# Swapping two TensorE blocks of twelve matmuls inside the attention loop: a query projection moves two units later, an output projection two units earlier

## The chip, the cores and the metric

The kernel runs on one core of a Trainium2 chip. The metric is the device time of one launch in microseconds. The engines are named as in the profile: PE (TensorE matmul), PEld (its weight load), DVE (VectorE), ACT (ScalarE), POOL (GpSimd), and SP (SyncE, which here only issues DMAs).

## The reference, cut to what matters

Two transformer-like layers on x of shape (4, 256, 256), fp32. The change lies in the attention of the second layer:

```python
qkv = einsum('bsh,oh->bso', xn, w_qkv).reshape(b, s, 32 + 2 * 4, 64)
q, k, v = qkv[:, :, :32], qkv[:, :, 32:36], qkv[:, :, 36:]
q, k = rope(q), rope(k)                      # rotate halves of the 64 columns
k, v = repeat(k, 8, axis=2), repeat(v, 8, axis=2)
scores = einsum('bqhd,bkhd->bhqk', q, k) * 64 ** -0.5
attn = softmax(where(causal, scores, lowest))
out = einsum('bhqk,bkhd->bqhd', attn, v).reshape(b, s, 32 * 64)
return einsum('bso,ho->bsh', out, w_o)
```

The first layer, and the feed-forward part of the second one, come before this loop and are not touched.

## The kernel before, in words

fp32 values are split in a high part (fp32r) and a rest, and each product is three matmuls (high by high, rest by high, high by rest).

The attention loop has 16 iterations `it` = (batch b, key/value head g), four iterations to a batch. An iteration has 8 query heads and 256 queries, cut into 6 units u (128 queries by 2 heads and 256 keys, or by 4 heads and 128 keys), so that there are 96 units n = 6 it + u. Each engine runs its own list, unit by unit:

- PE (lines 1304 to 1316), in unit n: `scores(n)` (L1243 and the mask L1246), `prob_T(n-2)`, four transposes (L966), in u = 4, 5, 0 and 2 a group of probabilities by values (`heads_out`, L1280; 12 or 6 matmuls; groups 0 and 1 are of the own iteration, groups 2 and 3 in u = 0 and 2 of the one before), then `fill(...)`, then `project_out`.
- `fill` projects a block of the future: `("q", it, half)` is four query heads, `("k", b)` the keys and `("v", b)` the values of a batch. Each is 12 matmuls (L1152; L1166 for v) into bank 6. Before it writes, it waits until the block before it has been copied out.
- `project_out(it-1, half)` (L1298) is 12 matmuls that multiply two head pairs of the iteration before by w_o. Half 1 waits for `o_done` of group 3, which DVE gives in `heads_lo`, in unit u = 2.
- ACT: `probs_T` (L566), `probs` (exponentials, L556), `heads_hi` (L571), and last `copies` (L492), which copies a filled q or k block into `raw`.
- DVE: `maxima` (L904), `normalise` of unit n-1 (L914, L918), `probs_lo` of n-2 (L924), `heads_lo` (L930), `values` for a v block (L865, L867), and `add_out` (L936) once for each batch.
- POOL rotates each q and k block in five operations (L629, L631, L639, L640, L641); L631 needs `turned`.
- SP, for block m in the order of `BLOCKS`: `turn_halves(m+1)` (four DMAs raw to turned, L368/L369, as soon as raw is there), and then `place_heads(m)` (four DMAs split to qT, L387, or eight to kT, L390, as soon as POOL has made the block). So a block is placed after the next one has been copied to `raw`, turned halves and all. PE waits for the placed block at u = 0 (half 0, and keys at g = 0) and at u = 3 (half 1).

Before the change q(it+2, 0) is filled at u = 3, q(it+1, 1) at u = 0, k(b+1) at u = 4 of g = 1, and v(b+1) at u = 4 of g = 2.

Of the kernel before, what the change touches and what calls it, by code (L numbers as in the profile page):

```python
# [18 lines left out]
HKV = 4  # L19
# [11 lines left out]
ITS = B * HKV  # L31
UNITS = 6
# [49 lines left out]
def build(nc, seq, w_qkv0, w_out0, pm, w_ffn0, bias0, w_qkv1, w_o1, w_fc, w_proj, vec, const, out):  # L82
    with ExitStack() as ctx:
# [138 lines left out]
        def of_batch(it):  # L222

            return it // HKV, it % HKV

        def fills_at(it, u):

            b, g = of_batch(it)
            if u == 3 and it + 2 < ITS:
                return [("q", it + 2, 0)]  # L230
            if u == 0 and it + 1 < ITS:
                return [("q", it + 1, 1)]
            if u == 4 and g == 1 and b + 1 < B:
                return [("k", b + 1)]
            if u == 4 and g == 2 and b + 1 < B:
                return [("v", b + 1)]
            return []
# [49 lines left out]
        def group_at(n):  # L287

            it, u = n // UNITS, n % UNITS
            if u not in GROUP_AT:  # L290
                return None
            back, i = GROUP_AT[u]
            return (it + back, i) if 0 <= it + back < ITS else None
# [366 lines left out]
        def _(dve):  # L660
# [198 lines left out]
            def values(b):  # L859

                if b == 0:
                    dve.wait_ge(v_zero, 2)
                val = filled_by(dve, ("v", b))[:, :].rearrange("p (c g d) -> p c g d", c=2, g=HKV)
                hi, lo = (v_blocks(b % 2)[:, :, :, w, 1, :].rearrange("p g c d -> p c g d") for w in range(2))
                dve.tensor_copy(hi, val).then_inc(v_hi, 1)  # L865
                dve.wait_ge(v_hi, b + 1)
                dve.tensor_tensor(lo, val, hi.bitcast(F32), ALU.subtract).then_inc(v_done, 1)  # L867

            def new_values(fills):
                for what, *which in fills:  # L870
                    if what == "v":
                        values(*which)
# [28 lines left out]
            def maxima(n):  # L901
                dve.wait_ge(s_full, n + 1)
                _, heads, _, _ = unit_heads(n % UNITS)
                dve.tensor_reduce(neg_max[n // UNITS % 2][:, unit_columns(n % UNITS)],  # L904
                                  bank[n % 2][:, :].rearrange("p (h k) -> p h k", h=heads),
                                  AX.X, ALU.max, negate=True).then_inc(s_max, 1)

            def normalise(n):

                dve.wait_ge(s_exp, n + 1)  # L910
                _, heads, _, wide = unit_heads(n % UNITS)
                own = unit_columns(n % UNITS)
                par = n // UNITS % 2
                dve.reciprocal(rsum[par][:, own], sums[par][:, own]).then_inc(rs_done, 1)  # L914
                dve.wait_ge(rs_done, n + 1)
                share = rsum[par][:, own].rearrange("p (h k) -> p h k", k=1).to_broadcast([P, heads, wide])
                a = prob[n % 3][:, :].rearrange("p (h k) -> p h k", h=heads)
                dve.tensor_tensor(a, a, share, ALU.mult).then_inc(s_norm, 1)  # L918

            def probs_lo(n):  # L920

                dve.wait_ge(t_hi, n + 1)
                hi, lo = (w[:, n % 4, :] for w in probT)
                dve.tensor_tensor(lo, bank[2 + n % 2][:, :], hi.bitcast(F32), ALU.subtract).then_inc(t_lo, 1)  # L924

            def heads_lo(it, i):

                dve.wait_ge(o_hi, it * 4 + i + 1)
                hi, lo = group_place(it, i)
                dve.tensor_tensor(lo, group_bank(i), hi.bitcast(F32), ALU.subtract).then_inc(o_done, 1)  # L930

            def add_out(b):

                dve.wait_ge(out_full, b + 1)
                dst = x[:, b, :, :]
                dve.tensor_tensor(dst, dst, bank[BANK_OUT][:, :].rearrange("p (e n) -> p e n", e=2), ALU.add).then_inc(out_added, 1)  # L936

            for n in range(N_UNITS + 3):
                if n % (HKV * UNITS) == UNITS and n > HKV * UNITS:
                    add_out(n // (HKV * UNITS) - 1)  # L940
                if n < N_UNITS:
                    maxima(n)
                if 1 <= n < N_UNITS + 1:
                    normalise(n - 1)
                if 2 <= n < N_UNITS + 2:
                    probs_lo(n - 2)
                if group_at(n):
                    heads_lo(*group_at(n))
                if n < N_UNITS:
                    new_values(fills_at(n // UNITS, n % UNITS))  # L950
            add_out(B - 1)


        @block.tensor
        def _(pe):
# [215 lines left out]
            def fill(fills):  # L1171
                for f in fills:
                    if f[0] == "q":
                        b, g = of_batch(f[1])
                        project_heads(f, b, HG * DH * g + 4 * DH * f[2])
                    elif f[0] == "k":
                        project_heads(f, f[1], H * DH)
                    else:
                        project_values(f, f[1])
# [48 lines left out]
            def scores(n):  # L1228
                it, u = n // UNITS, n % UNITS
                b, g = of_batch(it)  # L1230
                if u == 0 or u == 3:
                    has_landed(pe, BLOCK["q", it, u // 3])
                if u == 0 and g == 0:
                    has_landed(pe, BLOCK["k", b])
                if n >= 2:
                    pe.wait_ge(s_exp, n - 1)
                elif n == 0:
                    pe.wait_ge(f_gelu, TILES)
                ps = bank[n % 2]
                c, heads, h, keys = unit_heads(u)  # L1240
                for j in range(heads):
                    for s in range(2):
                        pe.matmul(ps[:, keys * j:keys * j + keys], qT[it % 2][:, h + j, P * c:P * c + P], kT[b % 2][:, g, s, 0:keys],  # L1243
                                  start=j == 0 and s == 0, stop=False, skip_group_check=True)
                diag = ps[:, :].rearrange("p (h k) -> p h k", h=heads)[:, :, P * c:P * c + P]
                pe.matmul(diag, ident_b[:, :], mask_b[:, 0:heads, :], start=False, stop=True,  # L1246
                          skip_group_check=True).then_inc(s_full, 1)

            def prob_T(n):
                pe.wait_ge(s_norm, n + 1)  # L1250
                if n >= 2:
                    pe.wait_ge(t_lo, n - 1)
                transposes(bank[2 + n % 2], [prob[n % 3][:, P * j:P * j + P] for j in range(4)]).then_inc(t_full, 1)
# [30 lines left out]
            def project_out(it, half):  # L1284

                b, g = of_batch(it)
                pe.wait_ge(o_done, it * 4 + 2 + 2 * half)
                if g == 0 and half == 0:
                    if b == 0:
                        pe.wait_ge(f_add, TILES)  # L1290
                    else:
                        pe.wait_ge(out_added, b)
                for e in range(2):
                    for s, w in W:
                        for j in (2 * half, 2 * half + 1):
                            first = g == 0 and half == 0 and e == 0 and (s, w) == (0, 0) and j == 0
                            final = g == HKV - 1 and half == 1 and e == 1 and (s, w) == (0, 1) and j == 3
                            ins = pe.matmul(bank[BANK_OUT][:, DIM * e:DIM * e + DIM], oT[it % 2][s][:, j, e:e + 2 * P - 1:2],  # L1298
                                            woT[w][:, 4 * g + j, :], start=first, stop=final, skip_group_check=True)
                if g == HKV - 1 and half == 1:  # L1300
                    ins.then_inc(out_full, 1)

            pe.wait_ge(const_done, 1)
            for n in range(N_UNITS + 3):
                it, u = n // UNITS, n % UNITS
                if n < N_UNITS:
                    scores(n)
                if 2 <= n < N_UNITS + 2:
                    prob_T(n - 2)
                if group_at(n):  # L1310
                    heads_out(*group_at(n))
                if n < N_UNITS:
                    fill(fills_at(it, u))
                if it and u in (1, 5):
                    project_out(it - 1, u // 5)
            project_out(ITS - 1, 1)


# [23 lines left out]
```

## Time and profile before

| | us |
|---|---|
| median of 3 runs (lowest, highest) | 424.53 (424.29, 425.26) |
| the profiled execution's own time | 424.29 |
| its span, first to last instruction | 422.5 |
| PE busy | 389.1 (92%) |
| DVE busy | 356.6 (84%) |
| POOL busy | 283.2 (67%) |
| ACT busy | 263.4 (62%) |
| attention loop, first scores to the end | 122.6 to 422.5 |

The chain of waits starts at the last instruction and goes back to what released each step. An engine that stands in it sets the pace there. A timeline row gives start, duration, engine, line, operation, output and input, and in square brackets how long the engine had been idle and what released it.

### The profile page before, as it was taken

The page shows a single profiled execution, that of the slowest core. Times are in us where ns is not written, and L with a number is a line of the kernel's source. Part 1 is how long each engine was busy: PE and PEld are TensorE (multiplying, and loading weights), DVE is VectorE, ACT ScalarE, POOL GpSimd, SP SyncE. Part 2 cuts the span into 40 slices and gives each one's busy share as a digit, 9 for nine tenths or more (in the row PEclk, how much of TensorE's full clock was granted, in tenths as well). Part 3 has the DMA queues.
Part 4 walks back from the last instruction along what each step waited for, and adds up shares of the span by engine and source line. Part 5 has one row for each costly group of instructions (what it writes and reads, how often), then busy time and mean ns, then how long its engine had stood idle before and what let it go on. Part 6 is the DMA issues. An engine that isn't in the chain of part 4 may idle for free.

```text
span 422.5 us, 8674 instructions
## 1 busy us (share of the span) xinstructions
PE 389.1 (92%) x3002; PEld 359.5 (85%) x3002; DVE 356.6 (84%) x696; ACT 263.4 (62%) x818; POOL 283.2 (67%) x206
## 2 busy tenths in 40 slices
PE   3869776899978999999999999999999999999996
PEld 2456765699977899998999999999999999998985
DVE  3758799887738999999888998988799998887983
ACT  3360337877536676676757667776766767677771
POOL 6300142014979989999778999997899997779100
PEclk9988999999998999999999999999999999999999
DMA  7993050001445344553344455334446533443200
GB/s 223 378 348 102 0 200 1 2 1 40 112 110 122 94 102 114 137 126 76 81 95 101 115 136 150 78 93 98 96 104 148 140 77 88 97 99 93 77 2 25
DMA packets 39437, 45.20 MB, mean 107 GB/s; under 512 B 5601, under 2 KB 31970, under 8 KB 39138
## 3 DMA queue, kind: packets, MB, share of 16 engines
q1 hardware_dynamic: 39248, 44.65, 40.7%
q8 instruction: 24, 0.39, 0.4%
q14 instruction: 19, 0.16, 0.1%
q10 hardware_dynamic: 146, 0.00, 0.0%
HBM read 13.18 MB, written 1.05 MB: 34 GB/s over the span
## 4 chain that ended last, share of the span: by engine, by line
PE 60%; DVE 26%; ACT 4%; POOL 3%; DMA 2%; issue 2%; SPq 1%; POOLq 0%; ACTq 0%
PE bank L1280 12%; PE bank L966 10%; DVE prob L918 9%; PE bank L1243 9%; PE bank L1298 9%; PE bank L1152 9%; DVE neg_max L904 4%; DVE probT_lo L924 3%; PE bank L1246 2%; PE bank L1024 2%; DMA wq<-in_L_attn_w_qkv_dram 2%; PE bank L1116 2%; PE bank L1093 2%; PE bank L984 2%; DVE oT_lo L930 1%
## 5 line engine op out<-in xcount | busy, mean ns | idle before, releaser
L918 DVE TENSOR_TENSOR prob<-prob,rsum 128x512 f32<-128x512 f32 x96 | 110.7, 1154 | 3.3
L556 ACT ACTIVATE prob<-bank,neg_max 128x256 f32<-128x256 f32 (+1 forms) x256 | 104.5, 421 | 8.4 <-DVE neg_max L904 8.0
L566 ACT ACTIVATE probT_hi<-bank 128x512 fp32r<-128x512 f32 x96 | 57.4, 598 | 74.2 <-PE bank L966 73.9
L904 DVE TENSOR_REDUCE neg_max<-bank 128x2 f32<-128x512 f32 (+1 forms) x96 | 65.5, 682 | 19.1 <-PE bank L1246 19.0
L1280 PE MATMUL bank<-probT_hi,v 128*128 128x256 f32 x384 | 77.1, 297 | 0.0
L1243 PE MATMUL bank<-kT,qT 128*128 128x256 f32 (+1 forms) x512 | 73.6, 276 | 2.3 <-issue 1.6
L631 POOL TENSOR_TENSOR rope_b<-turned,cst 128x512 f32<-128x512 f32 x36 | 52.7, 1463 | 25.8 <-DMA turned<-raw 25.7
L1243 PEld LDWEIGHTS bank<-kT,qT 128*128 128x128 f32 x512 | 66.8, 192 | 2.7 <-issue 1.7
L924 DVE TENSOR_TENSOR probT_lo<-bank,probT_hi 128x512 fp32r<-128x512 f32 x96 | 65.2, 679 | 0.4 <-ACT probT_hi L566 0.4
L966 PE MATMUL bank<-cst,prob 128*128 128x128 f32 x384 | 59.1, 277 | 4.8 <-DVE prob L918 4.6
L1280 PEld LDWEIGHTS bank<-probT_hi,v 128*128 128x128 f32 x384 | 58.7, 190 | 4.4 <-DVE probT_lo L924 3.6
L629 POOL TENSOR_TENSOR rope_a<-raw,cst 128x512 f32<-128x512 f32 x36 | 55.7, 1547 | 0.0
L640 POOL TENSOR_TENSOR rope_a<-rope_a,rope_b 128x512 f32<-128x512 f32 x36 | 55.0, 1527 | 0.0
L1280 PE MATMUL bank<-probT_lo,v 128*128 128x256 f32 x192 | 54.1, 282 | 0.0
L966 PEld LDWEIGHTS bank<-cst,prob 128*128 128x128 f32 x384 | 44.9, 141 | 9.7 <-DVE prob L918 7.0
L556 ACT ACTIVATION_READ_ACCUMULATOR prob<-bank,neg_max 128x1 f32 x256 | 52.6, 205 | 0.0
L639 POOL TENSOR_TENSOR split_hi<-rope_a,rope_b 128x512 fp32r<-128x512 f32 x36 | 50.7, 1407 | 2.8
L641 POOL TENSOR_TENSOR split_lo<-rope_a,split_hi 128x512 fp32r<-128x512 f32 x36 | 50.1, 1392 | 2.8
L602 POOL TENSOR_TENSOR tok<-tok,neg_half 128x4 f32<-128x4 f32 (+1 forms) x6 | 7.6, 1271 | 46.1 <-DVE tok L671 39.0
L1280 PEld LDWEIGHTS bank<-probT_lo,v 128*128 128x128 f32 x192 | 36.3, 189 | 0.0
L930 DVE TENSOR_TENSOR oT_lo<-bank,oT_hi 128x256 fp32r<-128x256 f32 x64 | 26.5, 414 | 8.6 <-ACT oT_hi L571 8.4
L1152 PE MATMUL bank<-xT_hi,qkvT_hi 128*128 128x256 f32 x144 | 30.7, 295 | 0.0
(171 smaller groups left out, 788.3 us busy)
## 6 DMA issues: line engine op xcount, KB each, us to landing
turned<-raw SPq DMA_DIRECT2D x144, 64.0 KB, 2.0
qT<-split_hi SPq DMA_DIRECT2D x64, 128.0 KB, 2.4
qT<-split_lo SPq DMA_DIRECT2D x64, 128.0 KB, 2.4
nat_qkv<-in_L_attn_w_qkv_dram SPq DMA_DIRECT2D x1, 2560.0 KB, 23.1
wq<-in_L_attn_w_qkv_dram SPq DMA_DIRECT2D x4, 512.0 KB, 8.4
wout<-in_L_attn_w_out_dram SPq DMA_DIRECT2D x1, 2048.0 KB, 15.1
nat_o<-in_L_attn_w_o_dram SPq DMA_DIRECT2D x1, 2048.0 KB, 8.5
kT<-split_hi SPq DMA_DIRECT2D x16, 128.0 KB, 2.4
```

The lines of the kernel that those rows point to most:

```text
L556: ins = nc.scalar.activation(prob[n % 3][:, wide * j:wide * j + wide], bank[n % 2][:, wide * j:wide * j + wide], ACT.Exp, bias=neg_max[it ...
L566: nc.scalar.activation(probT[0][:, n % 4, :], bank[2 + n % 2][:, :], ACT.Copy).then_inc(t_hi, 1)
L629: pool.tensor_tensor(a, whole, cos, ALU.mult)
L631: own_done(pool.tensor_tensor(z, half, sin, ALU.mult))
L640: own_done(pool.tensor_tensor(a, a, z, ALU.add))
L904: dve.tensor_reduce(neg_max[n // UNITS % 2][:, unit_columns(n % UNITS)], bank[n % 2][:, :].rearrange("p (h k) -> p h k", h=heads), AX.X, A ...
L918: dve.tensor_tensor(a, a, share, ALU.mult).then_inc(s_norm, 1)
L924: dve.tensor_tensor(lo, bank[2 + n % 2][:, :], hi.bitcast(F32), ALU.subtract).then_inc(t_lo, 1)
L966: ins = pe.transpose(ps[:, P * j:P * j + P], a, ident)
L1152: ins = pe.matmul(bank[place][:, SEQ * j:SEQ * j + SEQ], qkvT[w][:, k, at:at + P], xT[s][:, k, SEQ * b:SEQ * b + SEQ], start=i == 0, stop= ...
L1243: pe.matmul(ps[:, keys * j:keys * j + keys], qT[it % 2][:, h + j, P * c:P * c + P], kT[b % 2][:, g, s, 0:keys], start=j == 0 and s == 0, s ...
L1280: ins = pe.matmul(group_bank(i), v[b % 2][:, DH * z:DH * z + P], p, start=m == 0, stop=m == last)
```

## The change

Three edits. The fill of q(it+2, 0) goes from u = 3 to u = 5 (the list `FILL`, and with it the order of the blocks on ACT, POOL and SP, follows: in iterations with g = 1 the block k(b+1) of u = 4 now comes ahead of q(it+2, 0)). The second half of the output projection goes from u = 5 to u = 3. `add_out` goes from the start of unit 24 b + 6 to the end of unit 24 b + 5.

```diff
         def fills_at(it, u):
-            if u == 3 and it + 2 < ITS:
+            if u == 5 and it + 2 < ITS:
                 return [("q", it + 2, 0)]
...
             for n in range(N_UNITS + 3):
-                if n % (HKV * UNITS) == UNITS and n > HKV * UNITS:
-                    add_out(n // (HKV * UNITS) - 1)
                 if n < N_UNITS:
                     maxima(n)
...
                     new_values(fills_at(n // UNITS, n % UNITS))
+                if n % (HKV * UNITS) == UNITS - 1 and n >= HKV * UNITS:
+                    add_out(n // (HKV * UNITS) - 1)
             add_out(B - 1)
...
                     fill(fills_at(it, u))
-                if it and u in (1, 5):
-                    project_out(it - 1, u // 5)
+                if it and u in (1, 3):
+                    project_out(it - 1, u // 3)
             project_out(ITS - 1, 1)
```

## Rows read from the trace of the kernel before

**Rows 1.** The page, chain that ended last, share of the span by engine.
```profile
PE 60%; DVE 26%; ACT 4%; POOL 3%; DMA 2%; issue 2%; SPq 1%; POOLq 0%; ACTq 0%
```
**Rows 2.** Chain in order of time: first scores of iterations 2, 4, ..., 14 (start, us, what).
```profile
158.76 0.47 PE bank L1243 x4
...
196.78 0.47 PE bank L1243 x4
...
233.03 0.47 PE bank L1243 x4
...
269.67 0.47 PE bank L1243 x4
...
305.78 0.47 PE bank L1243 x4
...
343.88 0.47 PE bank L1243 x4
...
379.00 0.47 PE bank L1243 x4
```
**Rows 3.** Chain, iteration 4: the fill at u = 3, group 1 at u = 5.
```profile
207.04 1.43 PE bank L1152 x12
...
212.04 0.92 PE bank L1280 x6
```
**Rows 4.** Timeline, iteration 4, u = 2 and 3: group 3, and PE reaching the fill.
```profile
206.00 0.40 ACT L571 ACTIVATE oT_hi<-bank 128x256 fp32r<-128x256 f32 x1
...
206.43 0.42 DVE L930 TENSOR_TENSOR oT_lo<-bank,oT_hi 128x256 fp32r<-128x256 f32 x1 [0.65 <-ACT oT_hi L571]
...
206.77 0.30 PEld L1152 LDWEIGHTS bank<-xT_hi,qkvT_hi 128*128 128x128 f32 x2
```
**Rows 5.** Timeline, iteration 4: DVE's normalise beside POOL, idle and busy.
```profile
200.14 0.60 ACT L492 ACTIVATE raw<-bank 128x512 f32<-128x512 f32 x1 [0.19 <-PE bank L1152]
...
204.50 0.69 DVE L918 TENSOR_TENSOR prob<-prob,rsum 128x512 f32<-128x512 f32 x1
...
204.69 1.64 POOL L631 TENSOR_TENSOR rope_b<-turned,cst 128x512 f32<-128x512 f32 x1 [2.32 <-DMA turned<-raw]
...
209.91 1.41 DVE L918 TENSOR_TENSOR prob<-prob,rsum 128x512 f32<-128x512 f32 x1
```
**Rows 6.** Busy time by stretch, iteration 6: length, PE, PEld, DVE, ACT, POOL.
```profile
233.00:252.00 19.00, 19.00 (x161) 18.43 (x160) 18.43 (x30) 12.25 (x44) 18.61 (x14) 1.00 0.52 123
```
**Rows 7.** Chain, the fill at u = 3 of iteration 0; busy time there, last PEclk, DMA, GB/s.
```profile
131.34 2.56 PE bank L1152 x12
...
131.00:134.00 3.00, 3.00 (x16) 3.00 (x15) 2.14 (x4) 2.05 (x10) 3.00 (x3) 0.50 0.19 44
```
**Rows 8.** Timeline, units 4 and 6: a wait of DVE, a wait of PE.
```profile
134.66 0.69 DVE L904 TENSOR_REDUCE neg_max<-bank 128x2 f32<-128x512 f32 x1 [1.48 <-PE bank L1246]
...
139.98 0.65 PE L966 MATMUL bank<-cst,prob 128*128 128x128 f32 x4 [0.87 <-DVE prob L918]
```
**Rows 9.** Timeline: an issue of SP, k(2) copied, a POOL block, scores of unit 42.
```profile
220.93 0.65 SPq L387 DMA_DIRECT2D qT<-split_hi  x1
...
229.88 0.60 ACT L492 ACTIVATE raw<-bank 128x512 f32<-128x512 f32 x1 [1.05 <-PE bank L1152]
...
237.04 1.29 POOL L629 TENSOR_TENSOR rope_a<-raw,cst 128x512 f32<-128x512 f32 x1
...
244.41 1.73 POOL L629 TENSOR_TENSOR rope_a<-raw,cst 128x512 f32<-128x512 f32 x1
...
251.70 0.55 PEld L1243 LDWEIGHTS bank<-kT,qT 128*128 128x128 f32 x4
```
**Rows 10.** The page, DMA issues: KB and us from issue to landing.
```profile
turned<-raw SPq DMA_DIRECT2D x144, 64.0 KB, 2.0
...
qT<-split_lo SPq DMA_DIRECT2D x64, 128.0 KB, 2.4
```
**Rows 11.** Timeline, u = 4 of iteration 14: transposes without a chunk ahead.
```profile
390.40 0.66 PE L966 MATMUL bank<-cst,prob 128*128 128x128 f32 x4 [0.69 <-DVE prob L918]
```

## The prediction

> **What bounds the kernel now.** I read the chain of waits first. By engine it is 60% PE and 26% DVE [rows 1]: PE sets the pace of most of the loop, DVE of the rest, POOL and ACT hardly ever. In order of time the chain gives the start of every second iteration [rows 2]. Iterations 12 and 13, which have no k or v block, took 379.00 - 343.88 = 35.12 us, 17.56 each. A k or v block is one more chunk of 1.43 us [rows 3], so a pair with one should take 36.55. The pairs did 38.02 (2 and 3), 36.25 (4 and 5), 36.64 (6 and 7), 36.11 (8 and 9) and 38.10 (10 and 11). Two pairs are about 1.5 us over; the chain there is L904, L918 and L924, all DVE. So DVE costs some 3 us over PE's pace, and everything else is PE without a gap to speak of.
>
> Why DVE is at times the slower one shows in its longest operation. L918 takes 0.69 us where POOL is idle, at 204.50, and 1.41 where it starts while a POOL operation runs, at 209.91 [rows 5]. In iteration 6 POOL was busy 18.61 us of 19.00, DVE 18.43, and PE still 19.00 [rows 6]: with POOL never idle DVE just keeps up, or just doesn't.
>
> **The swap itself costs nothing on PE.** Both chunks are twelve matmuls of 128x256, 1.43 us. In iterations 1 to 13 each has both, before and after. `add_out` keeps its place in DVE's list: the end of unit 24 b + 5 and the start of 24 b + 6 are one point, with no v block in between. Before it waited for an output projection at the end of the same unit; now that is two units old, but DVE showed no wait there inside the loop, so 0 (bounds 0 to -0.3 for three of them, 0.1 each). The copy on ACT moves from u = 3 to u = 5, behind an idle stretch of ACT in either place (ACT is busy 62%): 0. What is left are five terms.
>
> **1. The new wait at u = 3, +1.0.** The output projection needs the rest part of group 3, made one unit earlier. It ended at 206.43 + 0.42 = 206.85; PE's first weight load of the chunk at this place was at 206.77 [rows 4]. With some 0.05 for the signal PE stands 0.11 us. The chain into it is ACT's four exponentials and L571, which PE's own transposes release, so it is the same in every iteration that PE paces. Nine of them (1, 4 to 9, 12, 13) make 1.0. In the four paced by DVE the lag is some 0.3, hidden by DVE being late anyway: what queues behind the waiting matmul is scores(u = 4), and DVE takes up its maxima only some 0.7 us after they are ready there. Bounds 0 (the wait at group 1 in u = 5, where L1280 took 0.92 for six matmuls and not the 0.71 of half of 1.43, shrinks by as much [rows 3]) and 2.5 (0.11 nine times and 0.35 four times).
>
> **2. The start, -0.9.** In iteration 0 nothing is projected out, so at u = 3 the fill simply goes. There it took 2.56 us, on the path, at a granted clock of 0.50 [rows 7], the lower of PE's two levels, 1.2 GHz, after PE had stood for most of 127 to 129 us, and DVE waited 1.48 for the scores behind it [rows 8]. At u = 5 it lies beside DVE, since PE stood 0.87 before the transposes at 139.98 [rows 8]. It then fills that gap and 0.5 us more: 1.43 - 0.87 = 0.56; and 1.48 - 0.56 = 0.9 gained. Bounds: 0 and -1.5.
>
> **3. The end, -0.8.** Iterations 14 and 15 have no fill. At u = 3 nothing stands between the transposes, and PE waits 0.69 for L918 at u = 4, in iteration 14 [rows 11] and the same in 15. The chunk of 1.43 that now goes there is 0.69 hidden, and is taken out of u = 5 whole: 2 x 0.69 = 1.4 gained at most. But scores(u = 4) come some 0.8 later, DVE and ACT must follow within the rest of the iteration, and POOL works about 3 us longer than before, which lengthens one or two L918 by 0.7. I take half and a bit, -0.8; bounds -1.4 and +0.4.
>
> **4. Late query blocks, +1.3.** This is the term that speaks most against the change. q(it+2, 0) was filled at the end of u = 3 and needed eight units later; now it has exactly six units, 17.5 us. Its way, with POOL free: from the copy's start to L631 4.55 us (200.14 to 204.69 [rows 5]), the rest of the block 244.41 - 237.04 = 7.37 less L629's 1.3, 6.05 [rows 9]; then three issues of SP by 0.65 until the last begins, and 2.4 to land [rows 9, 10]: 15.0 in all, slack 2.5. In steady running two blocks follow each other: the first ends 10.6 after its copy, the second 7.4 later, 18.0; the next copy comes at 17.5, and it anyway waits 4.55 for its turned halves. So no backlog, but POOL's idle time is one gap an iteration and not two.
>
> After a k block three blocks come within 6.5 us. For b = 1: q(6,0) copied at about 214.3, POOL done with it 224.9 and with q(6,1) 232.3; k(2), copied at 229.88 [rows 9], has its turned halves at 234.4 and is done at 240.5; q(7,0) is done 7.37 later, 247.9. SP has to place k first, eight issues of 0.65 = 5.2, until 245.7, then to turn q(7,1), four of about 0.6, until 248.2, and only then places q(7,0): last issue 250.2, landed 252.6. PE wants it for unit 42, 251.70 in the rows, or 251.9 with term 1: 0.7 late. Three such places (units 18, 42, 66). At 18 and 66 PE is late by DVE already, so that most of the 0.7 lies under the 1.5 that these pairs lose now; I take 0.3 each: 0.7 + 0.6 = 1.3. Bounds 0 (landing 0.9 earlier) and 6 (2 us late three times; single issues on SP took up to 2 us in place of 0.6).
>
> **5. DVE against POOL, +0.5.** POOL now works some 15 us without a break and then stands 2.5 us at u = 5 and 0. The nearest rows for such a stretch are iterations 6 and 7, 0.09 over PE's pace, and 2, 3, 10 and 11, 0.75 each over it [rows 2, 6]. The gap lets DVE catch up by one or two short L918 (0.7 each) an iteration. I go by the first for nine iterations, 0.05 each, and leave the other four as they are. Bounds -3.1 (those four lose nothing any more) and +6.8 (nine more at 0.75). The Trainium skill, page "SBUF — State Buffer", section "SBUF: two separate sides", says that a DVE operation with two SBUF inputs and a POOL operation that reads SBUF take a shared port pair as an exclusive lock for their whole length; the pair in rows 5 agrees. By that rule each L918 that meets POOL waits for the end of the running operation, so unbroken POOL work hits nearly every one; that is the slow rival below.
>
> **Sum.** 1.0 - 0.9 - 0.8 + 1.3 + 0.5 = +1.1. The profiled execution took 424.29, span 422.5 and 1.8 around it, which gives 425.4; that execution was 0.24 under the median, and on the median it is 425.6. I say 425.5. What a measurement here can tell from no change is about 0.2%, 0.85 us, so this lies near the border of "slower".
>
> **Rivals.**
> - DVE is relieved, faster. The long POOL gap resets the meeting of L918 and POOL, and the two DVE-paced pairs run at PE's pace: -3.1, and terms 1 to 3 give -0.7, blocks land in time: 420.7. For it: units before 42 and 18 with a gap run L918 at 0.69. Against: after a k block POOL has no gap for over 20 us, as before.
> - DVE becomes the bound (the lock, slower). It decides once a unit's L918 averages above what iteration 6 shows, some 1.35: then 0.75 an iteration, nine more iterations, +6.8, less 0.7 for terms 1 to 3, 430.6. For it: 38.02 and 38.10. Against: 36.64.
> - Query blocks late every iteration (slower). Slack 2.5 us is gone if POOL's and SP's way grows from 15.0 to over 17.5; one microsecond late in five or six iterations beside the three k places: +6, 429. For it: SP's issues of up to 2 us; POOL's operations grow from 1.3 to 1.7 beside DVE. Against: the next copy comes before POOL is through only by 0.5.
> - The swap does nothing in the loop: PE's pace is whole, start and end give -0.9 and -0.8, term 1 stands: 423.9.
>
> **Chances.** Forecast (425.0 to 426.6) 0.40; DVE relieved (420.5 to 423.6) 0.22; DVE the bound 0.12; blocks late 0.12; nothing 0.14. Faster: the relief, and 0.03 of "nothing": 0.25. Same: 0.11 of "nothing" and 0.19 of the forecast, 0.30. Slower: 0.21 of the forecast and the two slow rivals, 0.45. The range leaves out half of the slow rivals and the lowest part of the fast one: 421.4 to 429.5.
>
> **What would show it.** Term 1: waits of L1298 on L930 in about a dozen places, some 0.1 each; absent or above 0.3, it is wrong. Term 2: first scores of iteration 2 about 0.9 earlier, with no fill at half clock. Term 4: L1243 waits on a landing of qT at units 18, 42, 66, and only there. Term 5: iteration starts two apart at 35.3 or less for 12 and 13; 36 and more speaks for the lock. Term 3: the last two iterations 0.8 shorter in all. If pairs 2 and 3, 10 and 11 fall to 36.6, the fast rival holds.

## The result, and the profile after

The changed kernel took 432.08 us (median of 6 runs, 430.26 to 433.27), the kernel before on the same chip 425.42 (6 runs, 424.29 to 426.34): 1.0156 times as long, 95% interval 1.0124 to 1.0188. The forecast was 425.5 in a range of 421.4 to 429.5, "slower" the likeliest of the three signs. The sign came out; the size, 6.7 us instead of 1.1, lies outside the range.

The page of the changed kernel, its profiled execution at 432.42 us with a span of 430.6: the chain by engine, DVE's normalise, one of POOL's four-step operations.

```profile
POOL 41%; PE 25%; DVE 16%; issue 8%; ACT 3%; SPq 3%; DMA 2%; POOLq 0%; ACTq 0%
...
L918 DVE TENSOR_TENSOR prob<-prob,rsum 128x512 f32<-128x512 f32 x96 | 118.8, 1238 | 3.3
...
L631 POOL TENSOR_TENSOR rope_b<-turned,cst 128x512 f32<-128x512 f32 x36 | 51.6, 1434 | 34.5 <-DMA turned<-raw 34.5
```

Against [rows 1], 60% PE, the chain now runs through POOL and DVE. The chain names only one of several ways that end nearly together, so the shares say which engines are tight, not what each costs. L918 had a mean of 1154 ns before and has 1238 now. The waits of the changed kernel from 125 to 440 us (us in total, times, longest) say what PE's weight loads stood for:

```profile
PEld bank L966 <- DVE prob L918: 6.4, 9, 1.6
PEld bank L1243 <- DMA qT<-split_lo: 5.0, 4, 1.5
...
PEld bank L1298 <- DVE oT_lo L930: 3.4, 9, 1.1
```

The first was 7.0 in 11 places before. The second and third are the costs that terms 4 and 1 spoke of. One landing of the four is in iteration 0, where the kernel before has it too; the other three are units 18, 42 and 66. One of the nine L1298 waits (1.1) is the last projection's and was there before.

To see where the time sits I read in each iteration the start of the mask's weight load (PEld, L1246) that closes its first scores, and took the differences over pairs; those of before agree with [rows 2] to 0.01. Times in us; "loop" runs from the first of these loads to the end of DVE's last instruction (L936), which leaves out 3.0 us of the stretch from the first scores to the end of the span; "rest" is the profiled execution less the loop.

| kernel | median | 0, 1 | 2, 3 | 4, 5 | 6, 7 | 8, 9 | 10, 11 | 12, 13 | 14 to end | loop | rest |
|---|---|---|---|---|---|---|---|---|---|---|---|
| before | 425.42 | 35.91 | 38.02 | 36.25 | 36.64 | 36.12 | 38.09 | 35.12 | 40.76 | 296.91 | 127.4 |
| after | 432.08 | 35.02 | 38.20 | 37.01 | 38.08 | 37.04 | 38.60 | 36.08 | 42.40 | 302.43 | 130.0 |
| project at 3 only | 435.12 | 35.60 | 38.00 | 38.55 | 38.21 | 38.73 | 38.14 | 36.57 | 42.19 | 305.99 | 129.2 |
| fill at 5 only | 445.54 | 36.43 | 39.45 | 39.86 | 39.86 | 40.03 | 40.41 | 38.50 | 41.69 | 316.23 | 128.6 |
| short POOL, before | 420.52 | 32.56 | 36.61 | 36.27 | 36.78 | 36.25 | 36.27 | 35.26 | 40.20 | 290.20 | 129.2 |
| short POOL, after | 423.08 | 33.62 | 36.98 | 36.21 | 37.25 | 36.21 | 37.32 | 35.05 | 40.64 | 293.28 | 130.2 |
| exp in PSUM, before | 420.17 | 35.87 | 36.11 | 36.08 | 36.11 | 36.06 | 36.10 | 34.62 | 41.80 | 292.75 | 127.3 |
| the same again | 422.24 | 36.68 | 36.12 | 36.06 | 36.11 | 36.07 | 36.12 | 34.63 | 41.80 | 293.59 | 130.6 |
| exp in PSUM, after | 428.90 | 38.07 | 36.67 | 36.16 | 37.88 | 36.15 | 37.69 | 34.74 | 41.36 | 298.72 | 130.2 |
| old places at k | 427.79 | 34.98 | 37.31 | 36.94 | 37.10 | 36.09 | 37.83 | 36.72 | 41.37 | 298.34 | 129.3 |
| no wait at 3 | 431.25 | 35.03 | 37.48 | 37.76 | 38.74 | 36.76 | 39.04 | 36.04 | 42.27 | 303.12 | 127.5 |
| both cures | 424.31 | 37.95 | 36.19 | 36.12 | 36.33 | 36.11 | 36.20 | 34.67 | 41.34 | 294.91 | 130.9 |
| both, old start | 423.54 | 36.70 | 36.20 | 36.10 | 36.19 | 36.08 | 36.36 | 34.69 | 41.34 | 293.66 | 128.6 |

The last column is the same work in all rows but the two with the short POOL block, and yet goes from 127.3 to 130.9. So 2.6 of the 8.1 us between the two profiled executions (432.42 - 424.29) is not the loop, and the profiled execution of before was among the short ones in this. The granted clock from 27 to 77 us was 0.93 in it and 0.83 in that of the changed kernel, which may be a part of the 2.6. The loop itself lost 302.43 - 296.91 = 5.52; the medians are 6.7 apart, and where the other 1.1 lies is not shown. I compare loops, and the part from unit 12 (first scores of iteration 2) to the end, and medians only where several microseconds are at stake. "Both cures" was profiled in one of its slower executions; its row is used for the parts from unit 12 on, which are the same to 0.1 us in the run with the old start.

### The profile page after: what moved, and what is told of

The parts are those of the page before. It is cut to its first block, busy times and chain, and to the rows that moved or that the text cites. A ratio compares the mean times of both kernels' runs of the same rounds, so it can differ in the third digit from the quotient of the medians.

```text
span 430.6 us, 8658 instructions
## 1 busy us (share of the span) xinstructions
PE 394.0 (92%) x2986; PEld 362.4 (84%) x3002; DVE 364.1 (85%) x696; ACT 264.5 (61%) x818; POOL 280.4 (65%) x206
## 4 chain that ended last, share of the span: by engine, by line
POOL 41%; PE 25%; DVE 16%; issue 8%; ACT 3%; SPq 3%; DMA 2%; POOLq 0%; ACTq 0%
POOL rope_a L629 8%; POOL split_hi L639 8%; POOL rope_a L640 8%; POOL rope_b L631 8%; POOL split_lo L641 7%; PE bank L966 5%; DVE prob L918 5%; PE bank L1298 3%; PE bank L1280 3%; PE bank L1243 2%; PE bank L1152 2%; PE bank L1024 2%; DVE neg_max L904 2%; DMA wq<-in_L_attn_w_qkv_dram 2%; PE bank L1116 2%
## 5 line engine op out<-in xcount | busy, mean ns | idle before, releaser
L918 DVE TENSOR_TENSOR prob<-prob,rsum 128x512 f32<-128x512 f32 x96 | 118.8, 1238 | 3.3
L631 POOL TENSOR_TENSOR rope_b<-turned,cst 128x512 f32<-128x512 f32 x36 | 51.6, 1434 | 34.5 <-DMA turned<-raw 34.5
L966 PE MATMUL bank<-cst,prob 128*128 128x128 f32 x384 | 58.4, 275 | 5.8 <-DVE prob L918 4.6
L629 POOL TENSOR_TENSOR rope_a<-raw,cst 128x512 f32<-128x512 f32 x36 | 53.2, 1478 | 2.6 <-ACT raw L492 2.6
L639 POOL TENSOR_TENSOR split_hi<-rope_a,rope_b 128x512 fp32r<-128x512 f32 x36 | 52.1, 1447 | 2.7
L641 POOL TENSOR_TENSOR split_lo<-rope_a,split_hi 128x512 fp32r<-128x512 f32 x36 | 51.3, 1424 | 2.8
L640 POOL TENSOR_TENSOR rope_a<-rope_a,rope_b 128x512 f32<-128x512 f32 x36 | 53.0, 1472 | 0.0
L966 PEld LDWEIGHTS bank<-cst,prob 128*128 128x128 f32 x384 | 44.9, 141 | 8.9 <-DVE prob L918 6.4
L492 ACT ACTIVATE raw<-bank 128x512 f32<-128x512 f32 x36 | 21.5, 598 | 14.9 <-PE bank L1152 14.4
```

Of the source, the lines that this page charges most:

```text
L629: pool.tensor_tensor(a, whole, cos, ALU.mult)
L631: own_done(pool.tensor_tensor(z, half, sin, ALU.mult))
L639: pool.tensor_tensor(hi, a, z, ALU.add)
L640: own_done(pool.tensor_tensor(a, a, z, ALU.add))
L641: pool.tensor_tensor(lo, a, hi.bitcast(F32), ALU.subtract).then_inc(split_done, 1)
L966: ins = pe.transpose(ps[:, P * j:P * j + P], a, ident)
```

## The experiments

Two causes could be behind the loss: query blocks that land late (term 4) and L918 meeting POOL (term 5, and the rival of the lock). A third was the new wait (term 1).

**Each half of the swap alone.** On the kernel before, first only the output projection is moved, then only the fill:

```diff
-                if it and u in (1, 5):
-                    project_out(it - 1, u // 5)
+                if it and u in (1, 3):
+                    project_out(it - 1, u // 3)
```


> The kernel before with only the output projection moved: its half 1 goes from u = 5 to u = 3, where the fill stays ahead of it, so POOL gets its blocks as before. Theory A (the new fill time costs: DVE's L918 meets POOL in one long stretch, and blocks land late): the blocks keep their times, so this is within 1 us of before, and the start gains nothing. Theory B (the projection's place costs: it waits for group 3 of the unit before, and upsets the order of PE and DVE): 4 to 7 us slower than before, as the changed kernel. Loop pairs of iterations by A stay at 35.1 (12 and 13); by B they go to 36.

```diff
-            if u == 3 and it + 2 < ITS:
+            if u == 5 and it + 2 < ITS:
```


> The kernel before with only the fill of q(it+2, 0) moved to u = 5, where the output projection stays behind it: two chunks at u = 5, none at u = 3. Theory A: as slow as the changed kernel, 5 to 7 us over before, with waits of scores on a landing of 1.2 to 1.5 us at units 18, 42 and 66. Theory B: within 1 us of before, perhaps 1 us faster by the start.

Measured: 435.12 (1.0191 [1.0122, 1.026]) and 445.54 (1.0456 [1.0403, 1.0508]), against 426.1 for before on that chip. The loop of each half is longer than that of the whole (305.99 and 316.23 against 302.43); by the medians this is clear for the fill alone, while the interval of the projection alone overlaps that of the whole. Neither size was foreseen, and the landing waits expected of the second at units 18, 42 and 66 did not come: its one landing wait is that of iteration 0. The waits of the two, same columns as above, 125 to 440 us, the projection first:

```profile
PEld bank L966 <- DVE prob L918: 16.3, 19, 1.6
```
```profile
PEld bank L966 <- DVE prob L918: 27.0, 26, 2.0
```

PE's transposes wait for L918 6.4 us in the changed kernel, 16.3 and 27.0 here. A chunk of 1.43 us [rows 3] between the scores of a unit and the next transposes is what covers DVE's softmax. With both chunks in one unit another unit is bare, and PE stands there, although it has the same matmuls in all. These stalls come in every iteration from 1 to 14, nearly all at one place: with the projection moved at u = 0, behind the u = 5 that lost it, and with the fill moved at u = 4, behind the bare u = 3. One of each (timeline of the one and of the other; L966 are the transposes):

```profile
180.35 0.69 DVE L918 TENSOR_TENSOR prob<-prob,rsum 128x512 f32<-128x512 f32 x1
...
181.10 0.42 PEld L966 LDWEIGHTS bank<-cst,prob 128*128 128x128 f32 x4 [0.74 <-DVE prob L918]
181.10 0.66 PE L966 MATMUL bank<-cst,prob 128*128 128x128 f32 x4 [0.56 <-DVE prob L918]
```
```profile
192.50 0.66 PE L966 MATMUL bank<-cst,prob 128*128 128x128 f32 x4 [0.80 <-DVE prob L918]
```

L918 took its shortest time in the first, 0.69, and PE's weights still waited 0.74. So "the swap itself costs nothing on PE" holds only because it is a swap.

**POOL's work shortened.** The add L640 goes and the subtraction L641 becomes a memset, so a block holds POOL three operations of its kind and a memset instead of five; the rest part of q and k is zero. On before and on after:

```diff
-                pool.tensor_tensor(hi, a, z, ALU.add)
-                own_done(pool.tensor_tensor(a, a, z, ALU.add))
-                pool.tensor_tensor(lo, a, hi.bitcast(F32), ALU.subtract).then_inc(split_done, 1)
+                own_done(pool.tensor_tensor(hi, a, z, ALU.add))
+                pool.memset(lo.bitcast(F32), 0.0).then_inc(split_done, 1)
```


> The kernel before with a POOL block of three operations of two SBUF inputs and one memset, in place of five operations: the rest part of the rotated q and k is set to zero and not computed. Theory A: the two pairs of iterations paced by DVE (38.0 and 38.1 us) go to PE's 36.6, so 3 us faster than before, 421 to 422; L918 near 0.9 us in the mean in place of 1.15. Theory B: no change, within 1 us of before.

> The changed kernel with the same short POOL block (the rest part of the rotated q and k is set to zero and not computed). Theory A: the cost of the change goes: no landing is waited for at units 18, 42 and 66, L918 is short, and against the kernel before with the short block it is within 1.5 us (the wait at u = 3 adds 1 to 2, the start gives 0.9). Theory B: it stays 5 to 7 us behind the kernel before with the short block.

Measured: 420.52 (0.9889 [0.9822, 0.9955]) and 423.08 (0.9931 [0.9895, 0.9968]). The difference that the change makes shrinks from 6.7 to 2.6 us, and both are faster than before. 2.6 is more than the 1.5 that the expectation allowed if both causes were gone. L918's mean is 948 and 984 ns. The page of the first, chain by engine:

```profile
PE 81%; DVE 9%; ACT 4%; DMA 2%; SPq 2%; issue 1%; ACTq 0%
```

PE has 81% where [rows 1] has 60%. POOL is in both causes, though: it lengthens L918 and it is on the way of every block. So this pair shows POOL's part, not which cause. What is left of the change sits mostly in the start (1.1) and in the pairs 6, 7 and 10, 11 (0.5 and 1.1 us over the row above it), and none of it in 4, 5 and 8, 9.

**The meeting alone.** L918 read two SBUF tiles. Now ACT writes the exponentials back into the scores' PSUM bank and L918 reads them there, one input from PSUM and one from SBUF; the next scores in that bank wait for L918 instead of ACT. POOL's work is as before. On before, and on after:

```diff
-                    ins = nc.scalar.activation(prob[n % 3][:, wide * j:wide * j + wide], bank[n % 2][:, wide * j:wide * j + wide],
+                    ins = nc.scalar.activation(bank[n % 2][:, wide * j:wide * j + wide], bank[n % 2][:, wide * j:wide * j + wide],
...
-                dve.tensor_tensor(a, a, share, ALU.mult).then_inc(s_norm, 1)
+                dve.tensor_tensor(a, e, share, ALU.mult).then_inc(s_norm, 1)
...
-                    pe.wait_ge(s_exp, n - 1)
+                    pe.wait_ge(s_norm, n - 1)
```

(`a` is `prob`, `e` the bank; ACT's wait for a free `prob` goes to DVE, ahead of L918.)

> The kernel before, same results: ACT writes the exponentials back into the score bank in PSUM, and DVE's L918 reads them there (one PSUM and one SBUF input in place of two SBUF inputs) and writes prob in SBUF. The scores two units later now wait for L918 and not for the exponentials. POOL's work, the blocks' way and the two chunks stay. Theory A (L918 is held up by POOL because both read two SBUF operands): L918 is 0.7 us in all 96 units in place of 1.15 in the mean, no pair of iterations is paced by DVE, 36.6 us at most, 3 to 5 us faster than before. Theory B (the stretch of L918 is not due to its SBUF inputs): L918 stays at 1.15 to 1.25 in the mean, and the new wait of the scores makes it 1 to 10 us slower.

> The changed kernel with the exponentials in PSUM in the same way. The way of the blocks over POOL and SP keeps its burst after each k block. Theory A with two parts: the part of L918 goes, the part of the late blocks (some 1.3 us at each of units 18, 42 and 66) stays, and becomes longer where PE arrives earlier: 3 to 5 us slower than the kernel before with the exponentials in PSUM, and 3 to 5 us faster than the changed kernel. If L918 were all of the change's cost, the two would be within 1 us; if it were none of it, 6 to 7 us apart.

Measured: 420.17 (0.9886 [0.9843, 0.993]) on before, 428.9 (1.0063 [1.002, 1.0106]) on after. The kernel on before, from its page: the chain by engine, and L918:

```profile
PE 81%; DVE 9%; ACT 5%; DMA 2%; issue 2%; SPq 1%; another core or an unknown queue 0%; ACTq 0%
...
L918 DVE TENSOR_TENSOR prob<-bank,rsum 128x512 f32<-128x512 f32 x96 | 66.3, 691 | 3.3
```

and from its timeline, an L918 that starts inside an operation of POOL:

```profile
205.17 1.29 POOL L638 TENSOR_TENSOR rope_a<-rope_a,rope_b 128x512 f32<-128x512 f32 x1
205.43 0.69 DVE L918 TENSOR_TENSOR prob<-bank,rsum 128x512 f32<-128x512 f32 x1
```

All 96 L918 now take 0.69 us, beside POOL too, where [rows 5] shows 1.41. The pairs 2, 3 and 10, 11 fall from 38.0 to 36.1. The Trainium skill, page "SBUF — State Buffer", section "Who interferes with whom", says that a DVE instruction with at most one SBUF input, outside the 2-port performance modes, does not contend with GpSimd, and one with two does with a GpSimd instruction that reads SBUF; the trace agrees, 0.691 mean against 1.154. The edit does two more things that this run does not separate: ACT's exponentials of 128x256 take 0.45 us there instead of 0.47, and the scores wait for L918, which makes the end 1.0 longer (41.80 against 40.76). That the meetings are the main part is borne out by the short POOL block, which leaves ACT alone and gains as much.

With the meetings gone, the change still costs: from unit 12 to the end 260.65 against 256.9, 3.8 us, in the pairs with units 18, 42 and 66 (0.6, 1.8, 1.6), and next to nothing in 4, 5, 8, 9 and 12, 13 (0.1 each); the end gives 0.4 back. This is the price of the late blocks by itself. By the medians the two are 8.7 us apart, where 3 to 5 was expected: in the profiled executions the other 5.0 is 2.2 in the first pair and 2.8 outside the loop, and the kernel on before took 422.24 when it was measured again (below), which would make it 6.7. So the 3.8 is a reading of the loop, not of the medians. The largest landing wait, in the timeline of the kernel on after:

```profile
256.81 0.30 PEld L1243 LDWEIGHTS bank<-kT,qT 128*128 128x128 f32 x2 [1.66 <-DMA qT<-split_lo]
```

**The landings alone.** The changed kernel with both chunks, fill and projection, at their old places in the iterations with g = 1. In three of the four (1, 5 and 9) the query block queued behind a k block; in iteration 13 there is no k block, and it moves all the same:

```diff
-            if u == 5 and it + 2 < ITS:
+            if u == (3 if g == 1 else 5) and it + 2 < ITS:
...
-                if it and u in (1, 3):
-                    project_out(it - 1, u // 3)
+                places = (1, 5) if it % HKV == 1 else (1, 3)
+                if it and u in places:
+                    project_out(it - 1, places.index(u))
```


> The changed kernel, but with both old places in the iterations with g = 1 (fill at u = 3 ahead of the k block, output projection at u = 5). Late blocks as a part of their own: no score waits on a landing at units 18, 42 and 66, which takes away 3 to 4 us of the 6.7 that the change costs. If the late blocks only take the place of a wait for DVE, the gain is under 1 us.

Measured: 427.79 (1.0043 [1.0011, 1.0075]). Its waits for landings in the whole span:

```profile
PEld bank L1243 <- DMA qT<-split_lo: 2.0, 3, 1.0
```

From 5.0 us to 2.0; the three that are left lie in iteration 0, at unit 21 (0.2) and at unit 75 (0.8), none at 18, 42 or 66. From unit 12 to the end it takes 263.4: 4.0 less than the changed kernel, and 2.4 more than before (261.0). That rest I put down to L918's meetings, its mean still 1224 ns; the run with both cures below bears it out. Of the 4.0, 2.65 lies in the three pairs with late blocks; the rest is in pairs without one, where only the moments at which L918 and POOL meet have changed.

**The new wait.** The changed kernel, but the projection at u = 3 takes the heads of one iteration further back, which are long there; the second half of each output is then of the wrong iteration:

```diff
-            def project_out(it, half):
+            def project_out(it, half, back=0):
...
-                pe.wait_ge(o_done, it * 4 + 2 + 2 * half)
+                pe.wait_ge(o_done, (it - back) * 4 + 2 + 2 * half)
...
-                    project_out(it - 1, u // 3)
+                    project_out(it - 1, u // 3, 1 if u == 3 and it >= 2 else 0)
```


> The changed kernel, where the projection at u = 3 multiplies the groups 2 and 3 of two iterations back (still in their buffer, long finished) in place of those of the iteration before, so that it waits for nothing; all else is the same, so the second half of each output projection is of the wrong iteration. If the wait at u = 3 costs: 1 to 2.5 us faster than the changed kernel. If it only moves a wait for DVE: within 0.5 us of it.

Measured: 431.25 (1.012 [1.0072, 1.0168]). The waits, over its whole span:

```profile
PEld bank L966 <- DVE prob L918: 7.9, 18, 1.6
...
PEld bank L1243 <- DMA qT<-split_lo: 5.5, 4, 1.9
...
PEld bank L1298 <- DVE oT_lo L930: 1.4, 2, 1.1
```

The L1298 waits went from 3.4 to 1.4 us, and from unit 12 to the end it takes 268.1, the changed kernel 267.4. Its interval overlaps that of the changed kernel (1.0124 to 1.0188). Two us of waits were taken away and nothing was gained in the loop: the waits for L918 grew from 6.4 to 7.9 and those for landings from 5.0 to 5.5, so that the three together are 14.8 us in both kernels.

**Both cures, and the better kernel again.** The old places at k and the exponentials in PSUM together; the exponentials in PSUM on before once more, on the same chip; then both cures with the old places in iteration 0 as well:

```diff
-            if u == (3 if g == 1 else 5) and it + 2 < ITS:
+            if u == (3 if g == 1 or it == 0 else 5) and it + 2 < ITS:
```


> The changed kernel with both causes taken away at once: exponentials in PSUM (L918 with one SBUF input) and the old places of fill and projection in iterations with g = 1. Same results. If L918 beside POOL and the late query blocks are together the whole cost of the change, this is within 1 us of the kernel before with the exponentials in PSUM (420.2), apart from a PE clock that falls by chance near the loop's start (up to 2 us): pairs of iterations at 36.2, a plain pair at 34.7, no wait on a landing in units 18, 42, 66, the end 0.4 us shorter. If a third cause is at work, it stays 2 us or more behind.

> The kernel before with the exponentials in PSUM once more, in five rounds and on the same chip as the run with both cures, to be compared with it and to give its gain over the kernel before a narrower interval: 1.1% (4 to 6 us) is expected. The pairs should be 36.1 and 34.6 us again.

> The kernel with both cures, and the fill of iteration 0 back at u = 3 as before the change. It tells what the changed start costs where L918 is not held up: from unit 12 on the kernel with both cures took as long as the kernel before with the exponentials in PSUM (257.0 and 256.9 us), but its first two iterations 37.95 against 36.68 and 35.87. If the emptied u = 3 of iteration 0 is the reason (PE stands there, and its clock is at the lower level for longer behind it), the first two iterations are 36 to 36.8 us here and the time 422 to 423. If the clock's fall is chance, the first two iterations can be anything from 35.9 to 38, and the median stays at 424.

Measured: 424.31 (0.9955 [0.992, 0.9989]), 422.24 (0.9931 [0.9896, 0.9966]) and 423.54 (0.9945 [0.9912, 0.9978]). From unit 12 to the end they take 257.0, 256.9 and 257.0 us, and the exponentials in PSUM on before 256.9. So the two causes are the whole cost of the change from unit 12 on: with both removed, the chunks that stay moved there cost and bring nothing. The first two medians, taken on one chip, are 2.1 apart with intervals that overlap; in the profiles 1.3 of it is the first pair. The best kernel of the study that leaves nothing out is before with the exponentials in PSUM, 420.17 and 422.24, which beats both kernels.

The start is less clear. With exponentials in PSUM the first pair took 38.07 and 37.95 where the fill goes at u = 5, and 35.87, 36.68 and 36.70 where it goes at u = 3 in iteration 0. The windows from 130 to 142 us (length; PE, PEld, DVE, ACT and POOL busy; granted clock; DMA share; GB/s) of the kernel on before and of that on after:

```profile
130.00:142.00 12.00, 11.31 (x81) 10.83 (x82) 8.87 (x19) 8.02 (x32) 11.11 (x9) 0.86 0.52 121
```
```profile
130.00:142.00 12.00, 10.12 (x50) 9.04 (x51) 6.33 (x12) 5.79 (x25) 10.07 (x9) 0.57 0.40 93
```

PE was granted 0.57 in place of 0.86, at its lower level of 1.2 GHz for most of that stretch, and did 50 matmuls where the other did 81; some of that difference is that its loop began 2.8 us later (first scores at 125.4 and 122.6). With the exponentials in PSUM the first pair goes by this figure: 38.1 and 38.0 us at 0.57 (on after, both cures), 36.7 at 0.72 and 0.73 (on before again, the old start), 35.9 at 0.86 (on before). At least a part goes with the execution, for 0.86 and 0.72, with 35.87 and 36.68, are two profiles of one and the same kernel; the second:

```profile
130.00:142.00 12.00, 10.79 (x67) 10.06 (x68) 6.70 (x14) 6.86 (x27) 11.69 (x10) 0.72 0.47 111
```

Where L918 reads two SBUF tiles the figure does not decide: the first pair is 35.0 at 1.00 in the changed kernel and 35.0 at 0.86 in the kernels "old places at k" and "no wait at 3", which have the same start. Whether the emptied u = 3 helps to bring on the 0.57, which came only with it, stays open. The medians do not tell it either: 423.54 and 422.24, taken on two chips, come with ratios whose intervals overlap.

## Why the prediction missed

**The swap costs nothing on PE: right, for a reason that it did not have.** It counted matmuls. The halves alone cost 9 and 19 us. What keeps the swap cheap is that every unit which had a chunk to cover DVE still has one. The part on `add_out` holds: DVE did its instructions in the same order in both kernels.

**Term 1, the wait at u = 3, +1.0: failed.** The waits came, in eight places of nearly 0.3 us each, where a dozen of 0.1 were said (and 206.85 + 0.05 - 206.77 is 0.13, not 0.11). Without them the loop is no shorter (268.1 against 267.4). The step was "the same in every iteration that PE paces"; in the changed kernel DVE or a landing sets the pace so often that the wait costs nothing of its own.

**Term 2, the start, -0.9: the number came out,** 35.91 to 35.02, and there is no stretch at half clock there (from 130 to 142 us 1.00 was granted, 0.86 in the kernel before). It does not owe this to the clock: "old places at k" and "no wait at 3" have the same start, were granted 0.86, and took 34.98 and 35.03. Why the same places go with 38 us at 0.57 once the exponentials are in PSUM is the open point above.

**Term 3, the end, -0.8: wrong sign, +1.6.** Where no L918 meets POOL, the mechanism gives half of what was said: 41.80 to 41.36, -0.4 (in a kernel whose end is itself 1.0 longer). The 0.69 of [rows 11] is gone in the changed kernel too, but PE stands 0.87 at the first transposes of iteration 15 and 0.58 at u = 5 of it. The first of these stands behind a bare u = 5, as the stalls of the projection moved alone do: that chunk was "taken out of u = 5 whole" without its cover being counted. What turned it most, as I read it, is the step "POOL works about 3 us longer, which lengthens one or two L918 by 0.7". In the timeline of the changed kernel these five in a row are longer than 0.69, four of them by 0.6 to 1.1:

```profile
387.09 0.93 DVE L918 TENSOR_TENSOR prob<-prob,rsum 128x512 f32<-128x512 f32 x1
...
390.11 1.82 DVE L918 TENSOR_TENSOR prob<-prob,rsum 128x512 f32<-128x512 f32 x1
...
393.23 1.64 DVE L918 TENSOR_TENSOR prob<-prob,rsum 128x512 f32<-128x512 f32 x1
...
396.52 1.28 DVE L918 TENSOR_TENSOR prob<-prob,rsum 128x512 f32<-128x512 f32 x1
...
399.12 1.74 DVE L918 TENSOR_TENSOR prob<-prob,rsum 128x512 f32<-128x512 f32 x1
```

Before, the same five took 0.86, 0.69, 0.69, 0.69 and 1.73. With the old places at k the six of iteration 14 had a mean of 1.14 instead of 1.43, and the end took 41.37.

**Term 4, late blocks, +1.3: the right three places, too small.** PE's first weight loads of units 18, 42 and 66, from the timeline of the changed kernel:

```profile
180.96 0.54 PEld L1243 LDWEIGHTS bank<-kT,qT 128*128 128x128 f32 x4 [1.19 <-DMA qT<-split_lo]
...
256.05 0.53 PEld L1243 LDWEIGHTS bank<-kT,qT 128*128 128x128 f32 x4 [1.31 <-DMA qT<-split_lo]
...
331.38 0.54 PEld L1243 LDWEIGHTS bank<-kT,qT 128*128 128x128 f32 x4 [1.52 <-DMA qT<-split_lo]
```

1.2 to 1.5 late, not 0.7. The way of q(7, 0) shows the step that failed (timeline: k(2) copied, POOL's first operations of the two blocks that follow it, SP's first issue of k, the first of four turns, the first and last placing of q(7, 0)):

```profile
232.53 0.60 ACT L492 ACTIVATE raw<-bank 128x512 f32<-128x512 f32 x1 [1.06 <-PE bank L1152]
...
242.99 1.30 POOL L629 TENSOR_TENSOR rope_a<-raw,cst 128x512 f32<-128x512 f32 x1
243.07 1.33 SPq L390 DMA_DIRECT2D kT<-split_hi  x2
248.76 0.57 SPq L368 DMA_DIRECT2D turned<-raw  x1
250.35 1.74 POOL L629 TENSOR_TENSOR rope_a<-raw,cst 128x512 f32<-128x512 f32 x1
251.34 0.65 SPq L387 DMA_DIRECT2D qT<-split_hi  x1
...
253.67 0.59 SPq L387 DMA_DIRECT2D qT<-split_lo  x1
```

POOL kept its forecast: done with k 10.5 after the copy, 10.6 said, and done with q(7, 0) at 250.35, 17.8 after the copy, 18.0 said. SP did not. k's eight issues took 243.07 to 248.76 with the gaps between them, 5.7 and not 5.2, and the placing of q(7, 0), though ready at 250.35, waited for the four turns of another block to go out until 251.34, and its last issue for 253.67. From the copy to PE's load it is 256.05 - 232.53 = 23.5; 22.7 was said. And PE wanted the block 22.2 after the copy. So POOL's time was right, and 0.8 us in SP's queue doubled the lateness, since the slack was nearly nothing.

How much was hidden was judged well for unit 18, whose pair lost 0.2, and for 66, 0.5; the pair with 42 lost 1.4. In these pairs it is 2.1 in all against 1.3 said. But that cover was DVE's lateness, not a gift: where it is gone the pairs of the same three blocks lose 3.9.

**Term 5, DVE against POOL, +0.5: mis-sized.** The three pairs with no late block lost 0.76, 0.92 and 0.96, 2.6 us in all, and with the landings cured 2.4 us are left from unit 12 on. Iterations go at one of two paces: 12 took 17.62 and 13 took 18.46, though they have the same work. In 13 POOL's gap ends just where an L918 begins (timeline):

```profile
371.64 1.29 POOL L631 TENSOR_TENSOR rope_b<-turned,cst 128x512 f32<-128x512 f32 x1 [2.34 <-DMA turned<-raw]
371.65 1.83 DVE L918 TENSOR_TENSOR prob<-prob,rsum 128x512 f32<-128x512 f32 x1
373.01 1.60 POOL L639 TENSOR_TENSOR split_hi<-rope_a,rope_b 128x512 fp32r<-128x512 f32 x1
...
374.58 1.29 POOL L640 TENSOR_TENSOR rope_a<-rope_a,rope_b 128x512 f32<-128x512 f32 x1
374.78 1.63 DVE L918 TENSOR_TENSOR prob<-prob,rsum 128x512 f32<-128x512 f32 x1
```

L918 starts 0.01 after POOL, takes 1.83, and ends 0.55 after POOL's operation has; POOL's next then takes 1.60 instead of 1.29, and the next L918 meets the one after that. The L918 of the six units of iteration 13 took 1.83, 1.63, 1.29, 1.74, 1.41 and 0.93, mean 1.47, over the 1.35 that the rival named as its point of decision. In iteration 12 they took 0.69, 0.96, 0.94, 1.38, 1.30 and 0.71, mean 1.00. Before, iterations 12 and 13 had three 0.69 each and no more than two above 1.3. So the rival "DVE becomes the bound" was right for iterations such as 13, and not for all nine. The step that failed is to take iterations 6 and 7 of before as the pattern for nine others. That POOL's one long stretch gives L918 more chances to fall in step with it than two short ones do is my reading; no run changes the length of the stretch alone.

**The sum.** Said +1.1; the loop +5.5. Of the 4.4 that are missing 2.4 is the end (-0.8 to +1.6), 2.0 the pairs from 2 to 13 (1.0 + 1.3 + 0.5 = 2.8 to 4.8). What terms 3 and 5 had wrong is one and the same: that longer stretches of POOL would lengthen L918 once or twice at most. Its 96 took 118.8 us and not 110.7. From unit 12 on the two causes nearly add up: late blocks cost 3.8 alone, the meetings 2.4 once the blocks are cured, and together it is 267.4 - 261.0 = 6.4. That is in part luck, for stretch by stretch they do not: in the three pairs with late blocks they are 3.9 and -0.5 alone and 2.1 together, at the end -0.4 and 0.6 alone and 1.6 together. The rival of blocks late everywhere fell: three places only. The relief of DVE fell too: 38.20 and 38.60. The range and the chances gave each slow rival its place at a chance of 0.12 and none to both at once in part, which is what happened: 432.08 lies beyond both. (The rival of the late blocks also has a sum amiss, since 6 over 424.5 is 430.5, or 429.8 with the -0.7 of terms 1 to 3, and not 429.)

## What to carry to other kernels

Price a moved chunk by what it covers in its unit, not by its own length: a unit left without one made PE stand 0.5 to 1.8 us in nearly every iteration here, with the same matmuls in all. Where a load is filled later, count the way of the producer's queue issue by issue, with gaps and with what stands ahead of it, and treat a slack of a microsecond as none. Where DVE and POOL are both busy most of the time, look whether the long DVE operation reads two SBUF tiles; moving one input to PSUM gained 0.7 and 1.1% here, where no place tried for the chunks gained anything.

## What the runs showed of the hardware

In the changed kernel the same multiply of 128x512 took from 0.69 to 1.83 us, by when it began beside POOL, and POOL's five operations of that size 1.26 to 1.85. On the kernel before, with one input of DVE's multiply in PSUM, it took 0.69 in all 96, and POOL's multiply of the turned halves had a mean of 1.288 instead of 1.463. The granted clock of the stretch from 130 to 142 us was 0.86 in one profile of that kernel and 0.72 in another, with 0.8 us between their first pairs, and 0.57 to 1.00 over all kernels. What the profiled executions took outside the loop, the same work in all kernels but two, went from 127.3 to 130.9 us with what lies around the span, so one profile of each kernel can't settle 2 us.
